# A transformer block: attention scores in four row groups over four shared PSUM banks

## The diff under test

The four banks become one tensor `quad`. Each bank belongs to one row group of 32 rows, four heads: its first 256 columns take the k scores of the group's heads, the other 256 the q scores. With four heads to a contraction, `qm` has two copies instead of four. K and q scores now take turns in the banks: the q scores of tile T+2 wait for the exponentials of tile T+1, and the k scores for the maxima. The maxima land in columns 0 to 3 of each set of 32 in `nmx`, the rest of which is zero; one transpose puts each row group's maxima on its own rows. The weighted values are cut in two halves around the q scores. The group work has new places: some beside the exponentials, some beside the maxima. The scaling to `xh` moves from ScalarE to GpSimd, the casts to `qmb` and `kmb` from VectorE to GpSimd. Some functions are left out below (the statistics' functions, which only have new names and places, the sync engine's shift by one group, and the end of the stage, which is written out instead of two more steps).

```diff
-        spair = ctx.enter_context(nc.psum_tensor("spair", [P, 2, 512], F32))
+        quad = ctx.enter_context(nc.psum_tensor("quad", [P, RG, 512], F32))
+        bank = [single[0][:], single[1][:], quad[:, 0], quad[:, 1], single[2][:], single[3][:]]
+        pair = quad[:, 2:4]
...
-    qm = sb("qm", [P, 2, GB, 4, L])
+    qm = sb("qm", [P, 2, GB, 2, L])
-    qmb = sb("qmb", [P, 2, GB, 4, L], BF16)
+    qmb = sb("qmb", [P, 2, GB, 2, L], BF16)
-    pt = sb("pt", [P, 2, 2, 2, 4 * L])
+    pt = sb("pt", [P, 2, RG, 2, 2 * L])
-    nmx = sb("nmx", [P, 2, 16], BF16)
-    mT = sb("mT", [16, 2, P], BF16)
+    nmx = sb("nmx", [P, 2, RG, P // RG], BF16)
+    mT = sb("mT", [P, 2, P], BF16)
...
+                    wait(pool, p_r, g + 3)
+                    wait(pool, d_x1, g + 3)
+                    wait(pool, t_b, g + 1)
+                    pool.tensor_tensor(xh[:, par], x1[:, par], r2[:, par].unsqueeze(2).broadcast_to([P, GT, D]),
+                                       ALU.mult).then_inc(p_xh, 1)
...
+                if valid(g + 1):
+                    pool.tensor_copy(qmb[:, o].rearrange("p b h q -> p (b h q)"),
+                                     qm[:, o].rearrange("p b h q -> p (b h q)")).then_inc(p_qb, 1)
+                    wait(pool, e_km, g + 2)
...
+                if valid(g + 1):
+                    pool.tensor_copy(kmb[:, o].rearrange("p b h k -> p (b h k)"),
+                                     km[:, o].rearrange("p b h k -> p (b h k)")).then_inc(p_qb, 1)
...
+            def exponentials(T, t):
+                if valid(T, NT):
+                    wait(act, t_pv, T - 1, NT)
+                    nc.scalar.activation(pt[:, t % 2].rearrange("p r b c -> p r (b c)"),
+                                         quad[:, :, 0:4 * L], ACT.Exp).then_inc(e_exp, 1)
...
+            def queries(g, o):
+                wait(act, t_q, g + 2)
+                wait(act, t_st, g * GT, NT)
+                wait(act, p_qb, 2 * g, 2 * NG)
+                for hp in range(2):
+                    last = nc.scalar.activation(
+                        qm[:, o, :, hp], g0[:].rearrange("p (b q) -> p b q", b=GB), ACT.Identity,
+                        bias=bqm[:, hp:hp + 1], scale=cols[:, C_MQ + hp:C_MQ + hp + 1])
+                last.then_inc(e_qm, 1)
...
+                if valid(T, NT):
+                    wait(dve, t_s, T + 1, NT)
+                    wait(dve, t_nm, T - 1, NT)
+                    nc.vector.tensor_reduce(nmx[:, t % 2, :, 0:4],
+                                            quad[:, :, 4 * L:].rearrange("p r (n k) -> p r n k", k=L),
...
-                    maxima(T, t)
+                    maxima(T + 2, t)
+                    normalise(T, t)
...
+                    if t == 1 and valid(g - 3):
+                        keep_logits(g - 3)
+                    if t == 1 and valid(g - 2):
+                        normal_b(g - 2, par)
+                    if t == 1 and valid(g + 3):
+                        stats_a(g + 3, o, 0, 2)
+                    if t == 2 and valid(g + 2):
+                        wait(dve, t_b, g + 3)
+                        wait(dve, t_v, g + 1)
+                        nc.vector.tensor_scalar(xnT[:, par], g1[:], cols[:, C_G1:C_G1 + 1],
+                                                cols[:, C_B1:C_B1 + 1], ALU.mult, ALU.add).then_inc(d_xnT, 1)
+                    if t == 2 and valid(g + 3):
+                        stats_a(g + 3, o, 2, GT)
+                        aggregate_a(g + 3, o)
...
                     if t == 3 and valid(g - 1):
+                        add_rows(g - 1)
+                        stats_b(g - 1, 0, 2)
...
+            def turn_maxima(T, t):
+                if valid(T, NT):
+                    wait(pe, d_max, T + 1, NT)
+                    wait(pe, e_ct, T - 2, NT)
+                    nc.tensor.transpose(mps, nmx[:, t % 2].rearrange("p r w -> p (r w)"), identb[:]).then_inc(t_nm, 1)
...
+            def scores_k(T, t, kpar, g):
+                if valid(T, NT):
+                    wait(pe, e_exp, T, NT)
+                    wait(pe, d_max, T + 1, NT)
+                    if t == 0:
+                        wait(pe, e_km, g + 1)
                     for b in range(2):
+                        for r in range(RG):
+                            rows = slice(r * P // RG, (r + 1) * P // RG)
+                            nc.tensor.matmul(quad[:, r, b * P:(b + 1) * P],
+                                             km[rows, kpar, t * 2 + b].rearrange("p h k -> p (h k)"),
+                                             qm[rows, kpar, t * 2 + b].rearrange("p h q -> p (h q)"),
+                                             start=(b == 0), stop=False, skip_group_check=True)
+            def less_maxima(T, t):
+                if valid(T, NT):
+                    wait(pe, e_mt, T + 1, NT)
+                    for b in range(2):
+                        for r in range(RG):
+                            rows = slice(r * P // RG, r * P // RG + 4)
+                            last = nc.tensor.matmul(quad[:, r, b * P:(b + 1) * P], msel[rows, b], mT[rows, t % 2],
+                                                    start=False, stop=(b == 1), skip_group_check=True)
+                    last.then_inc(t_st, 1)
+            def scores_q(T, t, qpar, g):
+                if valid(T, NT):
+                    wait(pe, e_exp, T, NT)
+                    wait(pe, d_max, T, NT)
+                    if t == 0:
+                        wait(pe, p_qb, 2 * (g + 1), 2 * NG)
+                    for b in range(2):
+                        for r in range(RG):
+                            rows = slice(r * P // RG, (r + 1) * P // RG)
+                            last = nc.tensor.matmul(quad[:, r, 4 * L + b * P:4 * L + (b + 1) * P],
+                                                    qmb[rows, qpar, t * 2 + b].rearrange("p h q -> p (h q)"),
+                                                    kmb[rows, qpar, t * 2 + b].rearrange("p h k -> p (h k)"),
+                                                    start=True, stop=True)
                     last.then_inc(t_s, 1)
 
...
+            def weighted(g, T, t, par, half):
                 if valid(T, NT):
+                    if half == 0:
+                        wait(pe, e_exp, T + 1, NT)
+                        if t == 0:
+                            wait(pe, e_vb, g + 1)
+                        wait(pe, d_ctx, T, NT)
+                        if t == 2:
+                            wait(pe, d_lg, g - 2)
+                    for r in range(half * RG // 2, (half + 1) * RG // 2):
+                        for hp in range(2):
                             for b in range(2):
                                 last = nc.tensor.matmul(
+                                    pv[b * L:(b + 1) * L, 2 * r + hp], pt[:, t % 2, r, b, hp * L:(hp + 1) * L],
+                                    vb[:, par, t * 2 + b, 2 * r + hp], start=True, stop=True)
+                    if half == 1:
+                        last.then_inc(t_pv, 1)
 
...
+            def beside_exp(g, t, par):
+                o = 1 - par
+                if t == 0 and valid(g + 1):
+                    wait(pe, d_xnT, g + 2)
+                    wait(pe, d_x3, g - 1)
+                    nc.tensor.matmul(g0[:], wqk[:, 0:D], xnT[:, o], start=True, stop=True).then_inc(t_q, 1)
+                if t == 1 and valid(g - 3):
+                    wait(pe, d_ctx, g * GT + t, NT)
+                    wait(pe, d_lg, g - 3)
+                    route(g - 3, o, lps)
+                if t == 2 and valid(g + 2):
+                    wait(pe, p_xh, g + 3)
+                    wait(pe, e_km, g + 2)
+                    for i in range(GT):
+                        last = nc.tensor.transpose(g1[:, i * P:(i + 1) * P], xh[:, par, i], ident[:])
+                    last.then_inc(t_b, 1)
+                if t == 3 and valid(g - 2):
+                    wait(pe, d_xnT, g + 3)
+                    turn_rows(g - 2, par)
+            def beside_max(g, t, par):
+                o = 1 - par
+                if t == 0 and valid(g + 1):
+                    wait(pe, e_x2n, g - 2)
+                    nc.tensor.matmul(g1[:], wqk[:, D:2 * D], xnT[:, o], start=True, stop=True).then_inc(t_k, 1)
+                if t == 1 and valid(g + 1):
+                    wait(pe, e_qm, g + 2)
+                    for i in range(GT):
+                        last = nc.tensor.matmul(g0[:, i * P:(i + 1) * P], xnT[:, o, i * P:(i + 1) * P], wv[:],
+                                                start=True, stop=True)
+                    last.then_inc(t_v, 1)
+                if t == 3 and valid(g - 1):
+                    wait(pe, e_vb, g + 2)
+                    project_out(g - 1, o)
...
+                    tk, gk, kpar = ((t + 1) % GT, g, par) if t < 3 else (0, g + 1, o)
+                    tq, gq, qpar = ((t + 2) % GT, g, par) if t < 2 else (t - 2, g + 1, o)
+                    turn_maxima(T + 1, t + 1)
+                    scores_k(T + 1, tk, kpar, gk)
```

(208 more changed lines are left out.)

332 lines of the change are left out of this document (92 added, 240 removed).

## The program it belongs to

```python
xn = _ln(x, ln1_g, ln1_b)
q, k, v = jnp.split(xn @ Wqkv + bqkv, 3, axis=-1)     # each to (b, s, 16, 8)
scores = jnp.einsum('bqhd,bkhd->bhqk', q, k) / jnp.sqrt(jnp.float32(dh))
attn = jax.nn.softmax(scores, axis=-1)
ctx = jnp.einsum('bhqk,bkhd->bqhd', attn, v).reshape(b, s, d)
x = x + ctx @ Wo + bo
xn2 = _ln(x, ln2_g, ln2_b)
...
return x + ff.reshape(b, s, d)
```

## Where the time went without the edit

| what | value |
|---|---|
| time before, median of 3 (lowest, highest) | 679.03 us (674.06, 693.72) |
| profiled execution, its own time | 670.74 us |
| its span | 668.9 us |
| busy over the span: PE, PEld, DVE, ACT, POOL | 91%, 74%, 68%, 54%, 49% |
| copies of q, ScalarE (L743), 64 instructions | 776 ns each |
| first and last VectorE maxima (L769) of the 64 | between 75 and 85 us; between 390 and 420 us |

### Profiler output for the unedited kernel

The page is one execution under the profiler, slowest core; times in us unless marked ns, Lnnn a source line. Parts: engine busy times, 40 slices in busy tenths (PEclk is TensorE's granted clock), DMA queues, the critical chain, the costliest instruction groups (busy, mean ns, idle before and its releaser), DMA issues. The chain is left out here.

```text
span 668.9 us, 19702 instructions
## 1 busy us (share of the span) xinstructions
PE 607.7 (91%) x6693; PEld 498.3 (74%) x6694; DVE 453.8 (68%) x1453; ACT 359.4 (54%) x827; POOL 325.6 (49%) x355
## 2 busy tenths in 40 slices
PE   3773799999999999999999998999999999999994
PEld 2552666677666776667766776789999999999993
DVE  5974564876787767777667764875654777777772
ACT  2540464576665666755757645544434465556652
POOL 6530533233343333442334112177776388888885
PEclk9997896999999999999999999899999999999997
DMA  7750542011222202222111131986563455555543
GB/s 202 228 162 6 155 127 65 5 57 39 80 81 80 63 26 68 79 79 74 40 44 47 33 97 64 328 245 181 170 181 95 88 70 75 69 74 65 73 61 28
DMA packets 95536, 63.57 MB, mean 95 GB/s; under 512 B 7267, under 2 KB 86708, under 8 KB 95236
## 3 DMA queue, kind: packets, MB, share of 16 engines
q1 hardware_dynamic: 80644, 49.07, 26.6%
q0 software_dynamic: 12464, 9.19, 9.8%
q10 hardware_dynamic: 2384, 4.74, 1.9%
HBM read 36.13 MB, written 26.85 MB: 94 GB/s over the span
## 5 line engine op out<-in xcount | busy, mean ns | idle before, releaser
L1170 POOL DMA_INDIRECT out<-ysb,number x71 | 113.1, 1593 | 34.0 <-issue 21.3
L769 DVE TENSOR_REDUCE nmx<-spair 128x16 bf16<-128x1024 f32 x64 | 78.1, 1221 | 60.8 <-PE spair L893 60.8
L1204 ACT ACTIVATE hT<-pair,w1b 128x128 f32<-128x128 f32 x284 | 80.9, 367 | 61.0 <-PE pair L1459 61.0
L711 ACT ACTIVATE pt<-pair 128x1024 f32<-128x1024 f32 x64 | 65.6, 1025 | 47.6 <-PE pair L920 46.0
L1164 POOL DMA_INDIRECT xs_dram<-xh,slot x64 | 64.3, 1004 | 36.3 <-issue 19.2
L936 PEld LDWEIGHTS bank<-vb,pt 128*64 128x64 f32 x2048 | 65.7, 139 | 18.5 <-issue 15.6
L1445 PE MATMUL bank<-w,hT 128*128 x568 | 75.2, 275 | 0.6 <-DVE yb L1350 0.4
L1459 PE MATMUL pair<-xsT,w1b 128*128 128x128 f32 x568 | 75.0, 275 | 0.0
L909 PE MATMUL pair<-qm,km 64*128 64x256 f32 x512 | 74.2, 409 | 0.0
L936 PE MATMUL bank<-vb,pt 128*64 128x18 f32 x2048 | 72.1, 213 | 0.0
L1445 PEld LDWEIGHTS bank<-w,hT 128*128 128x128 f32 x568 | 69.1, 192 | 1.0 <-issue 1.0
(11 more groups left out here) (216 smaller groups left out, 1158.0 us busy)
## 6 DMA issues: line engine op xcount, KB each, us to landing
xin<-in_x SPq DMA_DIRECT2D x32, 256.0 KB, 3.5
xs_dram<-blank SPq DMA_DIRECT2D x18, 260.0 KB, 3.7
xsl<-xs_dram SPq DMA_DIRECT2D x36, 130.0 KB, 2.3
cin<-in_ctx SPq DMA_DIRECT2D x16, 256.0 KB, 3.3
x_dram<-x SPq DMA_DIRECT2D x16, 256.0 KB, 2.3
xt_dram<-x2nT SPq DMA_DIRECT2D x16, 256.0 KB, 2.1
xg<-xt_dram SPq DMA_DIRECT2D x16, 256.0 KB, 3.4
x2g<-x_dram SPq DMA_DIRECT2D x16, 256.0 KB, 3.7
```

Source lines behind the costliest of these rows:

```text
L711: nc.scalar.activation(pt[:, q].rearrange("p r b c -> p (r b c)"), pair[:].rearrange("p r c -> p (r c)"), ACT.Exp).then_inc(e_exp, 1)
L769: nc.vector.tensor_reduce(nmx[:, t % 2], spair[:].rearrange("p r (n k) -> p (r n) k", k=L), AX.X, ALU.max, negate=True).then_inc(d_max, 1)
L1170: pool.indirect_dma_start(out, bass.IndirectOffsetOnAxis(ap=number[:, v % YB:v % YB + 1], axis=0), ysb[:, v % YB], None, compute_op=ALU.ad ...
L1204: last = nc.scalar.activation(hT[:, k, j], pair[:, k, j * P:(j + 1) * P], ACT.Gelu, bias=w1b[:, 2 * par + k, FF + j:FF + j + 1])
```

## Forecast, written ahead of the run

TensorE was taken to bound the attention stage; its work falling to 4.2 us and a 4.0 us chain, with uneven group work, gave 4.4 us a tile. Saving 0.6 us over 64 tiles, 38 us, gave 641 us, range 620 to 668.

## On the chip

The edit cost 7.4% of the run time.

| | time, median (lowest to highest) | ratio to before, 95% interval | span of the profiled execution | granted clock over the span |
|---|---|---|---|---|
| before | 676.54 us (668.86 to 693.72) | | 668.9 us | 0.974 |
| after | 726.79 us (718.25 to 729.70) | 1.0743 (1.0477 to 1.1009) | 727.5 us | 0.819 |

The change makes the kernel slower by 7%.

The account below looks back on a forecast made before the run.

Parts of the forecast that it names:

- TensorE bounds the stage: Attention stage: TensorE is busy 43.31 of 45 us, while VectorE and ScalarE have slack; 5.0 us a tile.
- the three products: TensorE's tile: k scores 1.13 to 0.7 us, subtraction of maxima 0.61 to 0.30, q scores 0.40 to 0.30.
- The closed chain: Shared banks: exponentials, q scores, maxima, turning them, k scores, subtraction and five hand-overs; about 4.0 us a tile.
- 64 tiles times 0.6 us is 38 us: Attention stage: each of 64 tiles was to take 4.4 us instead of 5.0, saving 38 us.
- Fill and the rest stay as they are: Outside the 64 tiles: fill and the expert stage were to stay unchanged.
- The strongest way to the other side: VectorE's in-order group work, about 1.2 us ahead of each reduction, stretches the chain to 5.2 us: 692 us; slower 0.08.

## Looking back

### Why the prediction was wrong

The forecast was 641 us; the kernel went from 676.54 to 726.79 us. The main cause: the new order leaves TensorE idle for about 2 us once in most groups of four tiles (16.9 us in 9 waits for the cast of k on GpSimd, between 130 and 440 us) and for shorter times at the maxima, and after these waits its granted clock falls to 1.2 GHz for some of the time, so that its products take longer. Over 32 tiles in the middle of the stage the clock is 0.68 where it was 1.00, and a tile takes 5.97 us instead of 5.12; of the 27.0 us by which these tiles grew, 5.5 us are idle time and 21.6 us busy time of TensorE. That it is mainly the clock, and not the waits as such, is shown by products that nothing reads (fillers), put where TensorE waits: they add work, take no dependency away, raise the clock there to 0.95 and take the ratio from 1.0743 (1.0477 to 1.1009) to 1.0307 (1.0241 to 1.0372). That a wait does this without the rest of the change is shown by the kernel before the change with only three small powers on GpSimd added once in a group, for which TensorE waits, 1.3 to 2.0 us each time but the first: 24.0 us of waiting went with 122 us more in the profiled execution (803.23 us instead of 671.43 by the medians), over 32 tiles the same 2145 recorded products keep TensorE busy 204.84 us instead of 157.28, and with fillers in the same wait the kernel took 724.90 us.

The smaller part is the wait itself. With fillers in it and the clock at 0.95 a tile still took 5.03 us; with GpSimd's casts put ahead of its other work, so that TensorE did not wait for them, and four fillers a group beside the maxima it took 4.58 us at 0.97.

Point by point:

- *TensorE bounds the stage, and the three products shrink by 0.8 us a tile.* The sizes are right: after the change, at full clock, the k scores take 0.73 us (0.7 was forecast), the subtraction 0.29 us and the q scores 0.29 us (0.30 each).
- *The closed chain takes about 4.0 us, a tile with its group work 4.4 us.* About right at full clock and where no cast is waited for: after the change the exponentials start at 188.29, 192.73 and 197.00 us in one stretch at 1.00, so 4.4 and 4.3 us apart. That spacing is the chain itself, a little longer than summed: the q scores start 0.43 us after the exponentials end (193.75 to 194.18 us), behind the first half of the weighted values. The 4.58 us of the kernel with the casts ahead and four fillers a group are near it.
- *So 64 tiles times 0.6 us is 38 us.* This is the step that failed: instead of 4.4 us, 0.6 less than before, a tile took 5.97 us over 32 tiles. The step carries durations read at a clock of 1.00 into an order in which TensorE waits, takes that clock as given and puts the wait for the cast at nothing. TensorE had been busy 43.31 of 45 us in the profile before; a chain through ScalarE, VectorE and GpSimd that takes nearly as long as TensorE's own work means that any lateness on it is idle time on TensorE. At 0.50 the same k scores take 1.24 us, and tiles take 6 to 8 us.
- *What was not weighed at all:* the casts' move to GpSimd. The diff shows the cast of k behind the copy of the normalised rows, in GpSimd's order. In the kernel before, VectorE's cast of k was done about 1 us before the q scores that need it; now it comes 2 us after they could start (nine waits of 1.45 to 2.06 us).
- *Fill and the rest stay as they are.* Wrong by 15 us: the first maxima come 8.8 us later and the time from the last maxima to the end is 6.0 us longer. In the fill GpSimd adds the second group's rows ahead of the first group's scaling, and waits 2.83 us for their DMA; how the 8.8 us divide further was not measured. The first tiles then run at a low clock too (0.58 from 85 to 130 us, against 0.89), which falls within the 64 tiles.
- *The strongest way to the other side, VectorE's group work ahead of a reduction.* It is there, about once in a group: with the casts put first, the reduction starts 1.2 us late behind the normalisation and TensorE waits up to 2.0 us (16 waits, 17.8 us, between 130 and 440 us). It was hidden behind the wait for the cast. As a longer chain it was priced at 692 us; with the casts put first and no fillers the kernel took 704.44 us, at a clock of 0.75 between 130 and 440 us.

On the clock the Trainium skill, "TensorE: Matmul & The Clock Gate", section "A second HAM failure mode: psum-queue depth-cycling", tells of a kernel in which short idle times between groups of products are frequent enough to make the clock swing between the two levels. The trace agrees in the main: between 130 and 440 us the clock falls from 1.00 fourteen times, about once in a group, to 0.50; twelve of the falls come after idle time of TensorE shortly ahead, and for two, at about 218.9 and 314.7 us, its records show none in the 10 us before.

Open is what lets the clock fall where TensorE shows no idle time: with fillers in the waits this still happened five times between 205 and 290 us, for about 4 us each. Whether the products in four row groups take part in it was not tested; with fillers they ran at 0.95 and 0.97. Why some groups recover sooner than others, and how much of the time each of the shorter waits costs, was not separated either. That putting the casts first helps without fillers is likely (697.04 to 707.83 us against 718.25 to 729.70) but the intervals of the two ratios overlap.

### What to carry to other kernels

A duration of TensorE is only worth as much as the clock beside it: when a change cuts TensorE's work and closes a chain around it, look for the place where TensorE will wait once in each turn, and price the products behind it at the lower clock as well. When an operation is moved to an engine with slack, what counts is not its busy share but what stands ahead of it in that engine's order, and what that waits for. Removing one wait may only uncover the next: here the cast's gave way to the maxima's, and only filling the waits kept the clock near its upper level.

### What the runs showed of the hardware

A wait for GpSimd put into the kernel before once in a group, 24.0 us of idle TensorE in 13 waits (4.9 us the longest), went with a span 122 us longer; with products that nothing reads in the same waits, and the clock at 0.94 instead of 0.75, it was 56 us longer (790.5 and 724.8 against 668.9 us). Over 32 tiles the same 2145 recorded products kept TensorE busy 157.28 us at a clock of 1.00 and 204.84 us at 0.75. Four products of 128x128 a group, beside the maxima and read by nothing, go with a clock of 0.97 where it was 0.80 with the same order of casts and without them (32 tiles each, 146.53 against 166.92 us). The clock also fell without idle time ahead: it stood at 1.00 over 10 us in which TensorE was busy 10.00 us, and at 0.58 over the next 4 us. Eight bf16 products of 128 columns took 0.29 us in four row groups of 32, against 0.40 us in two of 64.
